# Seven-product pairs of hidden tiles: six a batch instead of four, with the first group and the stores reordered

## Chip, cores and metric

One Trainium2 chip, one core. Times are device microseconds (us) of the whole program: 729.22 is the median of 3 runs of the kernel before (729.04 to 730.83).

## What is computed

Eight sequences of 512 rows and 512 columns. Each uses one of eight experts, given by an index, for an MLP with exact GELU, a residual, a layer norm and a rotation of neighbouring columns:

```
h = gelu(x @ Wi[e] + bi[e])            # 512x512 @ 512x2048
o = h @ Wo[e] + bo[e]                  # 512x2048 @ 2048x512
r = o + x
y = (r - mean(r)) * rsqrt(var(r) + eps) * gamma[e] + beta[e]
out: columns (0,1) of every 4 turned by theta[b], columns (2,3) by phi[b]
```

All in float32.

## The kernel before

**Precision.** Every operand of a matmul is split into a rounded high part (ScalarE, a cast to fp32r) and a low part (VectorE, raw minus high), and a product is three matmuls: high x high, high x low, low x high. So ScalarE and VectorE touch every weight tile and every hidden tile: `high_w` (line 485) and `low_w` (666) for a weight tile of 1024 columns (512 of Wi, 512 of Wo), `activate` (491: GELU, then the cast h_high) and `low_h` (673) for a hidden tile.

**Batches and tiles.** A batch is one sequence. Batches 0 and 7 are written out, 1 to 6 are a hardware loop on every engine. A batch has 16 tiles of 128 hidden units. `sum_hidden` (306) makes a hidden tile in a bank of `h_bank` (12 matmuls, 512 wide: 4 chunks of the depth times 3). `add_tile` (414) adds the tile's share to the four row banks (12 matmuls, 512 wide). `close_rows` (427) adds the last two tiles row bank by row bank. Tiles 0 to 3 (a ring has `RING` = 4 slots) are made first; batch 0 makes them together in `first_group` (373), as data arrives.

**Pairs.** Tiles 4 to 11 are made in `PAIRS` = 4 pairs with seven products instead of eight (Winograd's form of Strassen's product). A pair is a 2x2 block product of halves: two tiles by two halves of the depth, times two halves of depth by two halves of the 512 rows. Each product is 6 matmuls, 256 wide (`product`, 318), so 42 narrow ones replace 24 wide ones. It needs

- four sums of weights: `sum_weights` (678), VectorE, four operations; `high_s` (512) and `low_s` (694) split them;
- four sums of x, once a batch: `sum_x` (698), four operations; `high_t` (519) and `low_t` (716) split them, each in two parts;
- copies on ScalarE between the products (`pair`, 529: the seed, `fifth`, `partial`) and two additions in the banks on VectorE, `upper_right` (722) and `lower_right` (729).

On the matrix engine a pair is `six_products` (350), the output share of an earlier tile, `fourth_product` (367), and another output share. Product 1 waits for the pair's first `w_low`, product 5 (the second in order) for s_low and t_low, the fourth for `lower_right`.

**Rows.** After a batch, its rows are taken from the banks with the residual (`take_row`, 736), squared on ScalarE (`square_rows`, 525), scaled with two tables and rotated on VectorE (`scale_rows`, 750; `rotate_rows`, 758), four row blocks each; GpSimd makes 1/sqrt of the variance (`make_rstd`). This is done during the next batch: the steps stand at fixed places between its casts (`late` in VectorE's `batch`, 814). The tables are gamma and beta times sine or cosine (`scale_tables`, 550; `make_shift`, 772), from angles that `reduce_angles` (782) and `sines` (544) prepare once, in batch 0.

**Order.** Every engine's order is written by hand and kept by semaphores. SP issues the loads (`load_batch`, 228): tile t + 4 as soon as `w_split` says that tile t is split, and the next batch's x rows ahead of tile 5's load. GpSimd's queue issues the stores of the finished rows (`finish_rows`, 942) and the bias that is added to the residual by DMA (`add_bias`, 948).

## Time and profile before

| | |
|---|---|
| median of 3 runs | 729.22 us |
| the profiled execution | 730.49 us |
| its span in the profile | 728.7 us |
| TensorE (PE) busy | 698.0 us, 96% of the span, 3659 matmuls |
| VectorE (DVE) busy | 518.0 us, 71% |
| ScalarE (ACT) busy | 430.5 us, 59% |
| GpSimd (POOL) busy | 89.6 us, 12% |
| mean granted clock of TensorE | 0.986 |

The share of busy time tells which engine is nearly always at work; what it stops for is read from the timeline, where a row has the start, the duration, the engine, the line, the operation and its tiles, and in square brackets how long the engine stood idle before it and what ended this. Matmuls overlap in the pipeline: each is shown some 0.28 us (256 wide) or 0.39 us (512 wide) long, while the next one starts 0.12 or 0.23 us later. So the cost of a stretch is the distance between starts.

### The profile page before, as it was taken

The page shows a single profiled execution, that of the slowest core. Times are in us where ns is not written, and L with a number is a line of the kernel's source. Part 1 is how long each engine was busy: PE and PEld are TensorE (multiplying, and loading weights), DVE is VectorE, ACT ScalarE, POOL GpSimd, SP SyncE. Part 2 cuts the span into 40 slices and gives each one's busy share as a digit, 9 for nine tenths or more (in the row PEclk, how much of TensorE's full clock was granted, in tenths as well). Part 3 has the DMA queues.
Part 4 walks back from the last instruction along what each step waited for, and adds up shares of the span by engine and source line. Part 5 has one row for each costly group of instructions (what it writes and reads, how often), then busy time and mean ns, then how long its engine had stood idle before and what let it go on. Part 6 is the DMA issues. An engine that isn't in the chain of part 4 may idle for free.

```text
span 728.7 us, 11238 instructions
## 1 busy us (share of the span) xinstructions
PE 698.0 (96%) x3659; PEld 596.7 (82%) x3659; DVE 518.0 (71%) x826; ACT 430.5 (59%) x668; POOL 89.6 (12%) x160
## 2 busy tenths in 40 slices
PE   8499999999999999999999999999999999999995
PEld 5398887898888888898888988889887898888884
DVE  4666567976689666895678847797667966688657
ACT  5456656656566665565765657655666656556661
POOL 0020001130010300102001200013001130023002
PEclk9889999999999999999999999999999999999998
DMA  6663335463543734537345463546435363345401
GB/s 206 228 148 116 96 114 193 147 160 116 172 176 127 158 130 146 190 111 173 121 152 188 129 158 103 170 174 151 151 126 192 128 163 119 122 173 146 144 1 58
DMA packets 35206, 105.20 MB, mean 144 GB/s; under 512 B 4082, under 2 KB 6258, under 8 KB 34162
## 3 DMA queue, kind: packets, MB, share of 16 engines
q1 hardware_dynamic: 28050, 88.69, 36.1%
q0 software_dynamic: 6848, 15.73, 10.2%
q10 hardware_dynamic: 288, 0.52, 0.2%
q8 instruction: 11, 0.18, 0.1%
q14 instruction: 9, 0.07, 0.0%
HBM read 96.54 MB, written 8.39 MB: 144 GB/s over the span
## 4 chain that ended last, share of the span: by engine, by line
PE 87%; DVE 4%; ACT 3%; DMA 2%; issue 1%; SPq 1%; POOL 1%; POOLq 0%; ACTq 0%; DVEq 0%
PE row_bank L302 14%; PE row_bank L303 14%; PE row_bank L304 14%; PE h_bank L323 8%; PE h_bank L302 8%; PE h_bank L304 8%; PE h_bank L303 8%; PE h_bank L325 7%; PE h_bank L324 7%; DMA w_raw<-weights_dram 2%; DVE s_low L696 1%; ACT squares L526 1%; ACT s_high L517 1%; ACT hidden L497 1%; DVE result L769 0%
## 5 line engine op out<-in xcount | busy, mean ns | idle before, releaser
L302 PE MATMUL row_bank<-w_high,h_high 128*128 128x512 f32 x504 | 197.0, 391 | 0.0
L303 PE MATMUL row_bank<-w_low,h_high 128*128 128x512 f32 x504 | 196.8, 390 | 0.0
L304 PE MATMUL row_bank<-w_high,h_low 128*128 128x512 f32 x504 | 196.0, 389 | 0.0
L670 DVE TENSOR_TENSOR w_low<-w_raw,w_high 128x1024 fp32r<-128x1024 f32 x122 | 140.8, 1154 | 51.0 <-ACT w_high L489 51.0
L489 ACT CAST w_high<-w_raw 128x1024 fp32r<-128x1024 f32 x122 | 121.2, 994 | 83.5 <-PE row_bank L304 83.5
L676 DVE TENSOR_TENSOR h_low<-hidden,h_high 128x512 fp32r<-128x512 f32 x126 | 87.2, 692 | 77.6 <-ACT h_high L500 77.2
L497 ACT ACTIVATE hidden<-h_bank,bias 128x512 f32<-128x512 f32 x128 | 87.6, 684 | 73.4 <-PE h_bank L304 53.8
L304 PEld LDWEIGHTS row_bank<-w_high,h_low 128*128 128x128 f32 x504 | 94.7, 188 | 20.2
L302 PEld LDWEIGHTS row_bank<-w_high,h_high 128*128 128x128 f32 x504 | 94.8, 188 | 18.3 <-DVE h_low L676 0.5
L303 PEld LDWEIGHTS row_bank<-w_low,h_high 128*128 128x128 f32 x504 | 94.8, 188 | 17.2
L302 PE MATMUL h_bank<-x_high,w_high 128*128 128x512 f32 x240 | 93.5, 390 | 0.6 <-DVE w_low L898 0.6
L304 PE MATMUL h_bank<-x_high,w_low 128*128 128x512 f32 x240 | 93.4, 389 | 0.0
L303 PE MATMUL h_bank<-x_low,w_high 128*128 128x512 f32 x240 | 93.4, 389 | 0.0
L500 ACT CAST h_high<-hidden 128x512 fp32r<-128x512 f32 x126 | 78.3, 621 | 4.0
L323 PE MATMUL h_bank<-t_high,s_high 128*128 128x256 f32 x192 | 55.8, 291 | 12.0 <-DVE s_low L696 12.0
L946 POOL DMA_DIRECT2D out_dram<-result x28 | 16.8, 600 | 368.0 <-DVE result L769 368.0
L325 PE MATMUL h_bank<-t_high,s_low 128*128 128x256 f32 x192 | 54.9, 286 | 0.0
L324 PE MATMUL h_bank<-t_low,s_high 128*128 128x256 f32 x192 | 54.8, 286 | 0.0
L302 PEld LDWEIGHTS h_bank<-x_high,w_high 128*128 128x128 f32 x240 | 45.0, 188 | 10.7 <-DVE x_low L663 1.0
L304 PEld LDWEIGHTS h_bank<-x_high,w_low 128*128 128x128 f32 x240 | 45.0, 188 | 9.4
L303 PEld LDWEIGHTS h_bank<-x_low,w_high 128*128 128x128 f32 x240 | 45.1, 188 | 9.2
L696 DVE TENSOR_TENSOR s_low<-w_sums,s_high 128x1024 fp32r<-128x1024 f32 x32 | 39.2, 1225 | 12.9 <-ACT s_high L517 12.9
(127 smaller groups left out, 1058.2 us busy)
## 6 DMA issues: line engine op xcount, KB each, us to landing
w_raw<-weights_dram SPq DMA_DIRECT2D x124, 512.0 KB, 3.4
x_residual<-x_rows_dram SPq DMA_DIRECT2D x8, 1024.0 KB, 5.9
x_residual<-params_dram POOLq DMA_DIRECT2D x32, 256.0 KB, 6.9
x_raw<-xT_dram SPq DMA_DIRECT2D x30, 256.0 KB, 4.2
out_dram<-result POOLq DMA_DIRECT2D x28, 256.0 KB, 2.5
param<-params_dram SPq DMA_DIRECT2D x8, 512.0 KB, 7.3
w_raw<-weights_dram SPq DMA_DIRECT2D x7, 256.0 KB, 5.1
out_dram<-result SPq DMA_DIRECT2D x4, 256.0 KB, 2.0
```

Of the source, the lines that this page charges most:

```text
L302: pe.matmul(bank, s_high, m_high, start=first, stop=False)
L303: pe.matmul(bank, s_high, m_low, start=False, stop=False)
L304: return pe.matmul(bank, s_low, m_high, start=False, stop=last)
L323: pe.matmul(out_half, w_hi, x_hi, start=not onto and k == 0, stop=onto, skip_group_check=onto)
L324: pe.matmul(out_half, w_hi, x_lo, start=False, stop=onto, skip_group_check=onto)
L325: mm = pe.matmul(out_half, w_lo, x_hi, start=False, stop=onto or k == KC // 2 - 1, skip_group_check=onto)
L489: act.copy(high[:, part], w_raw[:, t % RING, part]).then_inc(w_high_ready, 1)
L497: act.activation(hidden[:, slot, :], h_bank[:, sum_bank(t), :], ACT.Gelu, bias=bias[:, bass.ds(TILES * e + t, 1)]).then_inc(hidden_ready, 1)
L500: act.copy(high, hidden[:, slot, :]).then_inc(h_high_ready, 1)
L670: dve.tensor_tensor(low[:, part], w_raw[:, t % RING, part], as_f32(high[:, part]), ALU.subtract).then_inc(w_split, 1)
L676: dve.tensor_tensor(low, hidden[:, t % RING, :], as_f32(high), ALU.subtract).then_inc(h_split, 1)
L696: dve.tensor_tensor(s_low[:], w_sums[:], as_f32(s_high[:]), ALU.subtract).then_inc(s_split, 1)
```

## The change

- `PAIRS` is 6. `pairs_of(b)` gives 6 pairs to batches 0 to 6 and 4 to batch 7, so in the former tiles 4 to 15 are all made in pairs. The bank and the used part of a tile now depend on the batch.
- The splits of the sums of x move from the end of the batch before into the batch itself: ScalarE's `high_t` after tile 2, then `high_s`, and only then tile 3 is activated. `low_t` is split in two: its first part with `low_s` before tile 3's `low_h`, its second after it. The matrix engine waits for the second part only ahead of product 7.
- The late row steps of VectorE and the sums of the next x stand at the end of each pair, after the casts, instead of before `upper_right`.
- The tables are scaled in pairs 4 and 5 of the batch; `high_x` and `low_x` of the next batch follow the last pair.
- In batch 0 the output halves of tiles 0 to 3 are split two and two, the sums of x stand between, the loads of x for batch 1 stand before tile 7's load instead of tile 5's, the third output share is moved between products 1 and 5 of pair 0, and the angles are handled after pair 1.
- The stores are issued by SP, after the loads that follow tiles 4, 7, 11 and 15, each after a wait for `normalized`. GpSimd keeps the roots and the bias.

```diff
-PAIRS = 4
+PAIRS = 6
...
-        out_order = ((0,), (1, 2), (3,), ())
+        out_order = ((0, 1), (2, 3), (), ())
...
+        def pairs_of(b):
+            return PAIRS - LAG * copy_of(b)
+        def in_pair(b, t):
+            return RING <= t < RING + 2 * pairs_of(b)
...
+            def store(b, s):
+                sp.wait_ge(normalized, SB * b + s + 1)
+                sp.dma_start(out[b, s], result[:, s, :]).then_inc(stored, 16)
...
-                    if t == 1 and not last:
+                    if t == (RING - 1 if is_first(b) else 1) and not last:
                         sp.wait_ge(x_split, KC * (b + 1))
                         sp.wait_ge(x_sums_step, 4 * (b + 1))
...
                     load_tile(e, t + RING, t % RING)
+                    if former is not None and t in (4, 7, 11):
+                        store(former, (4, 7, 11).index(t))
...
             def six_products(b, q):
...
-                pe.wait_ge(t_split, 2 * (b + 1))
+                if is_first(b) and q == 0:
+                    add_tile(b, t - LAG)
+                pe.wait_ge(t_split, 2 * b + 1)
                 pe.wait_ge(s_split, n)
...
                 pe.wait_ge(partial_copied, n)
+                pe.wait_ge(t_split, 2 * b + 2)
                 product(LOWER, weights_summed(3), x_summed(3)).then_inc(seventh_summed, 1)
...
-                for q in range(PAIRS):
+                for q in range(pairs_of(b)):
                     six_products(b, q)
+                    if is_first(b) and q == 0:
+                        add_tile(b, LAG + 1)
+                        fourth_product(b, q)
+                        continue
                     add_tile(b, LAG + 2 * q)
                     fourth_product(b, q)
                     add_tile(b, LAG + 2 * q + 1)
-                for t in range(TILES - RING, TILES):
+                for t in range(RING + 2 * pairs_of(b), TILES):
...
             def pair(b, e, q, last):
...
+                if not last and q >= PAIRS - 2:
+                    scale_tables(b, (cosines if q == PAIRS - 2 else sines_,))
                 high_ahead(b, t + LAG)
                 activate(b, e, t + 1)
...
+                    if t == RING - 1:
+                        high_s(b, 0)
                     activate(b, e, t)
...
                     if t == LAG:
                         high_ahead(b, t + LAG)
-                high_s(b, 0)
-                if is_first(b):
-                    sines()
-                for q in range(PAIRS):
+                    if t == LAG:
+                        high_t(b)
+                for q in range(pairs_of(b)):
                     pair(b, e, q, last)
+                    if is_first(b) and q == 1:
+                        sines()
...
+                    if is_first(b) and t < LAG:
+                        sum_x(b, range(2 * t, 2 * t + 2))
+                    if t == RING - 1:
+                        low_t(b, 0)
+                        low_s(b, 0)
                     low_h(b, t)
...
-                if rows_left:
-                    rotate_rows(former, 1)
-                late = {0: (scale_rows, 2), 1: (rotate_rows, 2), 2: (scale_rows, 3), 3: (rotate_rows, 3)} if last else \
-                    {1: (scale_rows, 2), 2: (rotate_rows, 2)}
-                for q in range(PAIRS):
+                low_t(b, 1)
+                late = {0: (rotate_rows, 1), 1: (scale_rows, 2), 2: (rotate_rows, 2), 3: (scale_rows, 3),
+                        4: (rotate_rows, 3)}
+                for q in range(pairs_of(b)):
                     t = RING + 2 * q
-                    if q + 1 < PAIRS:
+                    if q + 1 < pairs_of(b):
                         sum_weights(b, q + 1)
-                    if not last:
-                        sum_x(b + 1, range(q, q + 1))
-                    if rows_left and q in late:
-                        step, s = late[q]
-                        step(former, s)
                     upper_right(b, q)
...
                     low_w(b, t + LAG)
                     low_h(b, t + 1)
+                    if rows_left and q in late:
+                        step, s = late[q]
+                        step(former, s)
+                    if not last and 0 < q < PAIRS - 1:
+                        sum_x(b + 1, range(q - 1, q))
+                    if is_first(b) and q == 1:
+                        reduce_angles()
```

How the instructions stand. SP's queue in batch 0, from the first weight load of 128x1024 (tile 4) on. Before:

```order
L226 ISA [waits w_split]
L226 DMA w_raw<-weights_dram 128x1024
L238 DMA x_raw<-xT_dram 128x512 [waits x_sums_step,x_split]
L238 DMA x_raw<-xT_dram 128x512 x3
L226 ISA [waits w_split]
L226 DMA w_raw<-weights_dram 128x1024
L226 ISA [waits w_split]
L226 DMA w_raw<-weights_dram 128x1024
```

With the change:

```order
L232 ISA [waits w_split]
L232 DMA w_raw<-weights_dram 128x1024
L232 ISA [waits w_split]
L232 DMA w_raw<-weights_dram 128x1024
L232 ISA [waits w_split]
L232 DMA w_raw<-weights_dram 128x1024
L248 DMA x_raw<-xT_dram 128x512 [waits x_sums_step,x_split]
L248 DMA x_raw<-xT_dram 128x512 x3
```

The load of tile 5, and that of tile 6, now go out ahead of the x loads of the next batch.

ScalarE in the loop (batches 1 to 6), from the squares behind tile 2 on (ISA and REGISTER_ALU rows are waits and address arithmetic). Before:

```order
L526 ACTIVATE squares,square_total<-rows,minus_mean 128x512
L509 ISA
L487 ISA [waits tile_used]
L489 CAST w_high<-w_raw 128x1024 [waits w_landed0]
L494 REGISTER_ALU
L497 ISA [waits hidden_summed]
L497 ACTIVATE hidden<-h_bank,bias 128x512
L500 CAST h_high<-hidden 128x512 [waits hidden_ready]
L526 ACTIVATE squares,square_total<-rows,minus_mean 128x512
L514 REGISTER_ALU
L517 CAST s_high<-w_sums 128x1024 [waits w_sums_step]
```

With the change:

```order
L548 ACTIVATE squares,square_total<-rows,minus_mean 128x512
L531 ISA
L509 ISA [waits tile_used]
L511 CAST w_high<-w_raw 128x1024 [waits w_landed0]
L545 CAST t_high<-x_sums 128x1024 [waits x_sums_step]
L544 ISA
L545 CAST t_high<-x_sums 128x1024 [waits x_sums_step]
L536 ISA
L539 CAST s_high<-w_sums 128x1024 [waits w_sums_step]
L516 REGISTER_ALU
L519 ISA [waits hidden_summed]
L519 ACTIVATE hidden<-h_bank,bias 128x512
```

The casts of the sums of x (t_high) are new in this place, and s_high stands ahead of tile 3's activation instead of behind its squares.

VectorE in the loop, from the rotation of the first row block on. Before:

```order
L769 SCALAR_TENSOR_TENSOR result<-direct,rstd,shift 128x512 [waits result_free,rstd_ready,rotated]
L676 TENSOR_TENSOR h_low<-hidden,h_high 128x512 [waits h_high_ready]
L695 REGISTER_ALU
L696 TENSOR_TENSOR s_low<-w_sums,s_high 128x1024 [waits s_high_ready]
L754 SCALAR_TENSOR_TENSOR direct<-rows,minus_mean,by_cosine 128x512 [waits normalized]
L754 SCALAR_TENSOR_TENSOR crossed<-rows,minus_mean,by_sine 128x512
L762 TENSOR_TENSOR direct<-direct,crossed 128x256 [waits scaled]
L762 TENSOR_TENSOR direct<-direct,crossed 128x256
L769 SCALAR_TENSOR_TENSOR result<-direct,rstd,shift 128x512 [waits result_free,rstd_ready,rotated]
L687 TENSOR_TENSOR w_sums<-w_raw 128x256 [waits w_landed3,w_landed2,s_split]
```

With the change:

```order
L781 SCALAR_TENSOR_TENSOR result<-direct,rstd,shift 128x512 [waits result_free,rstd_ready,rotated]
L730 ISA
L731 TENSOR_TENSOR t_low<-x_sums,t_high 128x1024 [waits t_high_ready]
L707 REGISTER_ALU
L708 TENSOR_TENSOR s_low<-w_sums,s_high 128x1024 [waits s_high_ready]
L688 TENSOR_TENSOR h_low<-hidden,h_high 128x512 [waits h_high_ready]
L766 SCALAR_TENSOR_TENSOR direct<-rows,minus_mean,by_cosine 128x512 [waits normalized]
L766 SCALAR_TENSOR_TENSOR crossed<-rows,minus_mean,by_sine 128x512
L730 REGISTER_ALU
L731 TENSOR_TENSOR t_low<-x_sums,t_high 128x1024 [waits t_high_ready]
L699 TENSOR_TENSOR w_sums<-w_raw 128x256 [waits w_landed3,w_landed2,s_split]
```

Tile 3's low part stands behind two casts of sums, a t_low stands behind the scale step, and the rotation of the second block has left this place.

## Rows read from the trace of the kernel before

**Rows 1.** Windows of all engines: length, busy (instructions) by engine, clock, DMA

```profile
31.30:43.50 12.20, 8.00 (x37) 7.74 (x38) 8.40 (x20) 3.52 (x8) 3.75 (x4) 0.51 0.74 220
43.50:108.40 64.90, 64.90 (x351) 56.31 (x350) 40.45 (x60) 40.31 (x59) 0.00 (x0) 1.00 0.37 112
```

**Rows 2.** Timeline of PE, batch 3: third and fourth pair, and the rest

```profile
321.97 0.28 PE L323 MATMUL h_bank<-x_high,w_high 128*128 128x256 f32 x1
...
326.27 0.40 PE L302 MATMUL row_bank<-w_high,h_high 128*128 128x512 f32 x1
...
332.48 0.28 PE L323 MATMUL h_bank<-x_high,w_high 128*128 128x256 f32 x1
...
342.99 0.39 PE L302 MATMUL h_bank<-x_high,w_high 128*128 128x512 f32 x1
...
370.19 0.39 PE L302 MATMUL h_bank<-x_high,w_high 128*128 128x512 f32 x1
```

**Rows 3.** Timeline of PE, batch 3: its start and its first pair

```profile
282.92 0.39 PE L302 MATMUL h_bank<-x_high,w_high 128*128 128x512 f32 x1
...
299.24 0.28 PE L323 MATMUL h_bank<-x_high,w_high 128*128 128x256 f32 x1
...
301.22 0.35 PE L323 MATMUL h_bank<-t_high,s_high 128*128 128x256 f32 x1 [1.12 <-DVE s_low L696]
...
311.37 0.39 PE L323 MATMUL h_bank<-x_high,w_high 128*128 128x256 f32 x1
```

**Rows 4.** Waits of PE: us in total, times, longest

```profile
PE h_bank L323 <- DVE s_low L696: 12.0, 8, 4.2
```

**Rows 5.** Timeline of PE, batch 0 and the start of batch 1

```profile
18.34 0.39 PE L302 MATMUL row_bank<-w_high,h_high 128*128 128x512 f32 x1
...
31.30 0.58 PE L323 MATMUL h_bank<-x_high,w_high 128*128 128x256 f32 x1 [7.02 <-DVE w_low L670]
...
108.38 0.39 PE L302 MATMUL h_bank<-x_high,w_high 128*128 128x512 f32 x1
```

**Rows 6.** Timeline of ACT, batch 3: ahead of pair 0, and the t_high casts

```profile
294.08 1.05 ACT L489 CAST w_high<-w_raw 128x1024 fp32r<-128x1024 f32 x1 [0.65 <-PE row_bank L304]
...
298.79 1.03 ACT L517 CAST s_high<-w_sums 128x1024 fp32r<-128x1024 f32 x1
...
349.59 1.99 ACT L523 CAST t_high<-x_sums 128x1024 fp32r<-128x1024 f32 x2
```

**Rows 7.** Timeline of DVE, batch 3: end of the first rotation

```profile
297.09 0.75 DVE L769 SCALAR_TENSOR_TENSOR result<-direct,rstd,shift 128x512 f32<-128x512 f32 x1
```

**Rows 8.** Timeline of DVE, batch 3: the third pair

```profile
321.72 0.42 DVE L687 TENSOR_TENSOR w_sums<-w_raw 128x256 f32<-128x256 f32 x1
...
325.75 0.43 DVE L726 TENSOR_TENSOR h_bank<-h_bank,partial 128x256 f32<-128x256 f32 x1 [0.42 <-PE h_bank L325]
...
330.30 1.23 DVE L670 TENSOR_TENSOR w_low<-w_raw,w_high 128x1024 fp32r<-128x1024 f32 x1 [0.38 <-ACT w_high L489]
...
332.15 0.69 DVE L714 TENSOR_TENSOR x_sums<-x_raw,x_sums 128x512 f32<-128x512 f32 x1
```

**Rows 9.** Timeline of SP's queue and of DVE, batch 0

```profile
19.48 1.76 SPq L238 DMA_DIRECT2D x_raw<-xT_dram  x4
21.43 10.31 SPq L226 DMA_DIRECT2D w_raw<-weights_dram  x4
...
28.55 0.42 DVE L687 TENSOR_TENSOR w_sums<-w_raw 128x256 f32<-128x256 f32 x1 [5.58 <-DMA w_raw<-weights_dram]
```

**Rows 10.** Timeline of DVE and ACT, batch 0: the angles

```profile
33.43 0.17 DVE L798 TENSOR_SCALAR turns<-angle 128x16 f32<-128x16 f32 x1
...
35.30 0.21 ACT L547 ACTIVATE sine<-turned 128x16 f32<-128x16 f32 x1 [2.81 <-DVE to_cos L811]
```

**Rows 11.** Timeline of PE, batch 7: its first pair

```profile
648.31 0.28 PE L323 MATMUL h_bank<-x_high,w_high 128*128 128x256 f32 x1
...
661.10 0.39 PE L323 MATMUL h_bank<-x_high,w_high 128*128 128x256 f32 x1
```

More of the change, by code:

```diff
@@ L258, in load_batch @@
                     load_tile(e_next, slot, slot)
+                if former is not None:
+                    store(former, SB - 1)
             e_first = sp.value_load(experts[0:1, 0:1], min_val=0, max_val=E - 1)
@@ L494, in activate @@
                 act.wait_ge(hidden_summed, TILES * b + t + 1)
-                if RING <= t < TILES - RING and t % 2 == 0:
+                if in_pair(b, t) and t % 2 == 0:
                     act.wait_ge(upper_right_ready, nth(b, (t - RING) // 2))
-                act.activation(hidden[:, slot, :], h_bank[:, sum_bank(t), :], ACT.Gelu,
+                act.activation(hidden[:, slot, :], h_bank[:, sum_bank(b, t), :], ACT.Gelu,
                                bias=bias[:, bass.ds(TILES * e + t, 1)]).then_inc(hidden_ready, 1)
@@ L940, in make_rstd @@
                     .then_inc(rstd_ready, 1)
-            def finish_rows(b, s):
-                make_rstd(b, s)
-                pool.wait_ge(normalized, SB * b + s + 1)
-                pool.dma_start(out[b, s], result[:, s, :]).then_inc(stored, 16)
             def add_bias(b):
@@ L957, in batch @@
                 if former is not None:
-                    for s in range(SB - 1):
-                        finish_rows(former, s)
+                    for s in range(SB):
+                        make_rstd(former, s)
                 add_bias(b)
-                if former is not None:
-                    finish_rows(former, SB - 1)
                 if former is None:
```

81 lines of the change are left out of this document (23 added, 58 removed).

## Prediction

> **What bounds the kernel now.** I read the chain of waits first, then the matrix engine's timeline, then the stretches in which that engine stands still, and last the vector and scalar engines in those stretches. The windows show the matrix engine (PE) busy in all 64.90 us from 43.5 to 108.4 at a granted clock of 1.00, while the 12.2 us before it ran at 0.51 and were busy in 8.00 [rows 1]. So PE sets the time, in two ways: by the number of its products, and by a few places where it stops. Batch 3 (282.92 to 370.19, 87.27 us) stands for the six middle batches, which have this period to within 0.03 us.
>
> Prices of PE, as distances between starts [rows 2]. From 342.99 to 370.19 lie ten blocks of twelve 512-wide matmuls (four hidden tiles, four output tiles, and 24 that close the rows), so a block is 27.20/10 = 2.72 us. The pair that starts at 321.97 has 36 of its 256-wide matmuls in 4.30 us (0.119 each, 0.72 for a product of six), and with its seventh product and its two output tiles it takes 332.48 - 321.97 = 10.51 us. The two plain tiles that it replaces, with the same two output tiles, are four blocks, 10.88 us.
>
> Stops of PE. The first pair of batch 3 takes 311.37 - 299.24 = 12.13 us instead of 10.51, above all because product 5 waits 1.12 us for s_low at 301.22 [rows 3]. This wait stands in every batch, eight times, 12.0 us in all, the longest 4.2 [rows 4]. The largest stop is in batch 0: PE reaches row_bank at 18.34 and resumes the hidden products only at 31.30, after 7.02 us of waiting for w_low; batch 1 starts at 108.38 [rows 5].
>
> **The change, part by part.** *More pairs.* Batches 0 to 6 get two pairs more: 7 x 2 x (10.88 - 10.51) = 5.2 us less on PE. Here the Trainium skill would say otherwise in size. By the timeline a pair's 42 narrow matmuls cost 42 x 0.119 = 5.01 us against 5.44 for the 24 wide ones, a gain of 0.43, of which 0.06 is lost again in the output tiles beside it [rows 2]. TensorE: Matmul & The Clock Gate (Back-to-back issue gap) gives N/2.4 + 2.5 ns at full clock, 109 and 216 ns for the two widths. By this formula the gain would be 24 x 216 - 42 x 109 = 0.60 us instead of 0.43, an estimate that would add 14 x 0.17 = 2.4 us to the saving. The rows have 119 and 227 and decide.
>
> *The first pair of a middle batch.* The scalar engine (ACT) now casts t_high and s_high before it activates tile 3. From batch 3: w_high of tile 4 starts at 294.08 (after the first output tile) and takes 1.05; the two t_high casts take 1.99, where they now stand at the end of the batch; s_high takes 1.03 [rows 6]. So s_high is ready at 294.08 + 1.05 + 1.99 + 1.03 - 0.1 = 298.0, against 299.8 now. The vector engine (DVE) ends the first rotation at 297.84 and needs then 1.15 each for t_low of the first two sums and for s_low [rows 7] (both have the form of the w_low at 330.30, 1.23 long [rows 8], and follow each other at 1.15): 300.15, plus 0.14 until PE moves. PE reaches product 5 at 299.96, so a wait of 0.3 us is left of 1.12. Behind s_low now stand on DVE tile 3's low part, a scale step (1.4) and the second t_low (1.15), ready near 303.4; the new wait in front of product 7 then comes at about 303.2, 0.2 us more. With 0.2 for restarts the pair takes 4.30 + 0.7 + 5.5 + 0.71 = 11.2 instead of 12.13: 0.9 us. ACT's tile 3 starts 1.1 us later than now; PE wants it only in this pair's second output tile, more than 6 us away, so nothing waits.
>
> *The later pairs.* At the end of pairs 1 to 4 DVE now has one scale or rotate step and one sum of x. Batch 3's pair at 321.97 has this same set today: from w_sums at 321.72 over the x sum, the rotation and the long part that begins with upper right at 325.75 to the next x sum at 332.15 [rows 8] DVE goes round in 10.4 us, of which 0.42 is idle ahead of upper right, and PE did not stop (10.51). I take 0 for it; its cover is that 0.42, and beyond it about 0.8 us that w_low of the next pair is early today (ready at 331.53, wanted at 332.48).
>
> *Tables.* The cosine table (two activations, 1.4 us) now stands in pair 4 before w_high of tile 14. Such a cast waits some 0.6 us for an output tile anyway (0.65 at 294.08 [rows 6]), so it moves back by 0.8 to 0.9 us, and w_low has just this. Cost 0 to 0.3 a batch; I take 0. The sine table in pair 5 takes the place of the s_high that isn't needed there. x_high and x_low at the batch's end lie beside 5.44 us of closing products. Batch total: 87.27 - 0.74 - 0.93 = 85.6. **Six middle batches: 6 x 1.67 = 10.0 us.**
>
> *Batch 0.* Today SP issues the four x loads at 19.48, before the load of tile 5 (21.43), and the sums of tile 5 start only when it has landed, at 28.55 [rows 9]. Moved ahead, tile 5's load goes out near 15.3, as soon as DVE has split tile 1's output half, and the x loads go before tile 7, for which nothing waits until about 28. So the w_low stop goes. Late next is this chain. PE: two output tiles from 18.34 to 23.8; product 1 (w_low of tile 4 is done at 23.8: output tile 0 ends 21.1, w_high 1.05, w_low 1.15) to 24.5; output tile 2, moved in here, to 27.3. Meanwhile ACT casts t_high (2.0) and s_high (1.0) after w_high, and s_low is done at 26.5, in time. Products to 30.9, output tile 3 to 33.65, product 4 to 34.4. Pair 1 now follows with no output tile between: it wants w_low of tile 6, which comes after upper right (30.8), activation and cast (1.3), s_high (1.0), w_high (1.0) and the two DVE casts (1.2 + 1.2), at 35.8, a new stop of 1.4. Pair 1 ends at 46.5. The angles stand behind it: from 33.43 to the sines at 35.30 they take 1.87 us [rows 10], ACT waits for them in front of the seed copy of pair 2, and I count 1.7. Then four pairs (42.0) and the closing (5.44): batch 1 starts at 95.7 instead of 108.38. **12.7 us**, of which 0.74 are the two pairs; the rest is waiting, and the half clock [rows 1] that came with it, since no stop longer than 2 us is left. Bounds: 8 if half of the old stop stays, 14.5 if neither new stop shows.
>
> *Stores* move from POOL's queue to SP's. SP waits for `normalized` ahead of the loads of tiles 9, 12 and the next batch; by the order of DVE each is signalled before the split that SP waits for next, except the first, right after tile 4's split. Nothing is queued behind it that is wanted within 5 us: 0. POOL adds the bias some 20 us earlier, beside pair 0's load of tile 9; 0, up to 0.3 a batch.
>
> *Last batch.* It keeps four pairs. Its first pair takes 661.10 - 648.31 = 12.79 [rows 11], more than the others because a scale step stands before upper right; that step moves behind: 11.2, **1.5 us** less, 0.1 being given to the rotation that now stands between the casts of tiles 13 and 14.
>
> Sum: 12.7 + 10.0 + 1.5 = 24.2 us. The profiled execution took 730.49 us for a span of 728.7, so it would take 706.3; the median of the runs shown is 1.27 below it: 729.22 - 24.2 = **705.0 us**.
>
> **The rivals.**
> *The s_low wait stays.* t_high's 2 us now stand ahead of s_high. If DVE is some 0.8 us later than I have it, the middle batches gain only the 0.74 of the pairs and the last nothing: 12.7 + 4.4 + 0 = 17.1, 712.1 us. For it: DVE does three more things in that place. Against: ACT is 1.8 us earlier. 0.12.
> *Batch 0 keeps a stop.* Tile 5 or tile 7 lands late, as tiles 4 to 7 and the x loads still go out within some 7 us, and the half clock comes with it: gain 8 instead of 12.7, 709.7 us. 0.12.
> *Slower: DVE becomes the bound of pairs 1 to 4.* Its round of 10.4 us in a 10.51 us pair has almost no slack, and 24 pairs now have it where 12 had. If a round took 12.0 (the late step now stands behind the last low part, which waits for ACT, where it used to fill the time in front of upper right), PE would lose 1.5 in each of 24 pairs, 36 us: 729.2 - 24.2 + 36 = 741 us. It decides from 24.2/24 = 1.0 us a pair, a round of 11.5. Against it: the whole set of work is already in the pair of rows 8. 0.04.
> *Small slips*: 0.3 us in each pair, by tables, bias and DVE together, 46 pairs, 14 us: 719 us. 0.03.
> *Everything goes better*: the new stops in batch 0 and pair 0 don't show, 14.5 + 12 + 1.6 = 28: 701 us or less. 0.04.
> *Narrow matmuls at half a wide one.* At 2.72/24 = 0.1133 us instead of 0.119 the 14 new pairs would save 42 x 0.0061 = 0.26 us each, 3.6 in all: 701.4 us. Rows 2 speak against it. 0.01. The Trainium skill's formula for the gap, above, is of this kind.
> *No change*: the new pairs stand in the changed program; only a cancelling of both signs could do it. 0.02.
>
> **How the numbers follow.** The forecast has 0.62 and spans 702 to 709. The range takes in the first two rivals and the better case: 701 to 713, with about 0.1 left out. Faster by over 0.3% (2.2 us, about what can be told from no change here): 0.93; same: 0.02; slower: 0.05.
>
> **What the new profile would show.** PE: batch 1 starts near 95.7; period of the middle batches 85.6; pair 0 at 11.2 with waits for s_low and t_low of 0.3 and 0.2 instead of 1.1; pairs 1 to 4 at 10.5; in batch 0 no w_low wait over 2 us, one of 1.4 in front of pair 1, one of 1.7 in front of product 2 of pair 2, and a clock of 1.00 after 20 us. It would be wrong if pairs 1 to 4 are longer than 10.8, if the s_low wait is still 1 us, or if the first 60 us still have a stretch at half clock.

## The result, and the profile after

The changed kernel takes 701.29 us, the median of 4 runs (700.81 to 701.77), against 729.21 us before (729.04 to 730.83); the ratio is 0.961, with a 95% interval of 0.960 to 0.963, so 27.9 us less. Run again later it took 701.31 us (ratio 0.962, 0.961 to 0.963). Forecast were 705.0 us and a range of 701 to 713; the ratio, applied to the 729.22 us that the forecast starts from, gives 700.9, just below the range. The span is 699.1 us, 29.6 less than the 728.7 before. The sign and nearly every mechanism were right; the gain was larger than forecast.

From the page of the changed kernel, the span, the busy times and the clock by fortieths of the span:

```profile
span 699.1 us, 12144 instructions
...
PE 688.0 (98%) x3911; PEld 602.8 (86%) x3911; DVE 560.4 (80%) x924; ACT 453.4 (65%) x724; POOL 92.8 (13%) x132
...
PEclk9999999999999999999999999999999999999999
```

PE is busy 98% of the span (96% before). The granted clock is at nine tenths or more of the upper level (2.4 GHz) in every fortieth of the span, and at 1.00 in the windows below; the stretch at 0.51 of [rows 1] is gone, as the windows of all engines show (columns as there):

```profile
17.90:43.50 25.60, 24.38 (x147) 21.69 (x146) 20.99 (x33) 17.43 (x26) 3.72 (x4) 1.00 0.86 259
43.50:94.70 51.20, 50.00 (x300) 44.46 (x299) 36.70 (x67) 34.01 (x55) 0.00 (x0) 1.00 0.32 106
```

Timeline of PE, batch 0: first output tile, pair 0, pair 1, pair 2, its second product, and the start of batch 1. They answer to [rows 5]:

```profile
17.92 0.39 PE L318 MATMUL row_bank<-w_high,h_high 128*128 128x512 f32 x1
...
23.36 0.28 PE L339 MATMUL h_bank<-x_high,w_high 128*128 128x256 f32 x1
...
35.26 0.39 PE L339 MATMUL h_bank<-x_high,w_high 128*128 128x256 f32 x1 [1.22 <-DVE w_low L682]
...
45.86 0.28 PE L339 MATMUL h_bank<-x_high,w_high 128*128 128x256 f32 x1
...
48.65 0.39 PE L339 MATMUL h_bank<-x_high,w_high 128*128 128x256 f32 x1 [1.20 <-ACT h_bank L554]
...
94.76 0.39 PE L318 MATMUL h_bank<-x_high,w_high 128*128 128x512 f32 x1
```

The stop of 7.02 us is gone; PE goes from the output tiles into pair 0 without waiting. Two small new stops stand where the prediction had them, before pair 1 and inside pair 2. Batch 1 starts at 94.76 (before 108.38, forecast 95.7).

The cause stands on SP's queue and on DVE in batch 0 (compare [rows 9]):

```profile
14.10 3.45 SPq L232 DMA_DIRECT2D w_raw<-weights_dram  x3
19.06 1.76 SPq L248 DMA_DIRECT2D x_raw<-xT_dram  x4
...
20.10 0.42 DVE L699 TENSOR_TENSOR w_sums<-w_raw 128x256 f32<-128x256 f32 x1
```

Tiles 4, 5 and 6 are asked for between 14.1 and 17.6, and the sums of weights run at 20.10 without a wait, 8.4 us earlier than before.

Timeline of PE in the middle batch that starts at 265.28 (compare [rows 3]): its start, pair 0, product 5, product 7, pair 1, the next batch:

```profile
265.28 0.39 PE L318 MATMUL h_bank<-x_high,w_high 128*128 128x512 f32 x1
...
281.60 0.28 PE L339 MATMUL h_bank<-x_high,w_high 128*128 128x256 f32 x1
...
282.54 0.38 PE L339 MATMUL h_bank<-t_high,s_high 128*128 128x256 f32 x1
...
285.60 0.39 PE L339 MATMUL h_bank<-t_high,s_high 128*128 128x256 f32 x1
...
292.62 0.28 PE L339 MATMUL h_bank<-x_high,w_high 128*128 128x256 f32 x1
...
350.53 0.39 PE L318 MATMUL h_bank<-x_high,w_high 128*128 128x512 f32 x1
```

A batch takes 85.25 us (before 87.27, forecast 85.6), pair 0 takes 11.02 (before 12.13, forecast 11.2). The list of PE's waits no longer has the row of [rows 4]. What is left is that product 5 comes 0.23 us later than its place in line and product 7 0.09 us; the matmul behind each of these two comes another 0.1 us late. DVE in the same batch, the two parts of t_low with s_low between:

```profile
280.13 1.21 DVE L731 TENSOR_TENSOR t_low<-x_sums,t_high 128x1024 fp32r<-128x1024 f32 x1
281.27 1.21 DVE L708 TENSOR_TENSOR s_low<-w_sums,s_high 128x1024 fp32r<-128x1024 f32 x1
...
284.33 1.21 DVE L731 TENSOR_TENSOR t_low<-x_sums,t_high 128x1024 fp32r<-128x1024 f32 x1
```

s_low is done 17.2 us into the batch and product 5 starts at 17.3; the prediction had 17.2 and 17.4.

At the program's end, PE's last matmul, and then DVE's last operation:

```profile
692.08 0.39 PE L320 MATMUL row_bank<-t_high,t_low 128*128 128x512 f32 x1
```

```profile
695.88 0.75 DVE L781 SCALAR_TENSOR_TENSOR result<-direct,rstd,shift 128x512 f32<-128x512 f32 x1 [0.16 <-DVE direct L774]
```

The span ends 7.02 us after that matmul; before it was 8.95 (719.75 to 728.7). The prediction has no term for this. So the 29.6 us of the span are:

| | measured | forecast |
|---|---|---|
| batch 0: start of batch 1, 108.38 to 94.76 | 13.6 | 12.7 |
| six middle batches: 6 x 2.01, by the starts of batches 1 and 7 | 12.1 | 10.0 |
| batch 7: start to last matmul, 87.76 to 85.80 | 1.96 | 1.5 |
| last matmul to the span's end, 8.95 to 7.02 | 1.9 | 0 |

### The profile page after: what moved, and what is told of

It is laid out like the page before. It is cut to its first block, busy times and chain, and to the rows that moved or that the text cites. A ratio compares the mean times of both kernels' runs of the same rounds, so it can differ in the third digit from the quotient of the medians.

```text
span 699.1 us, 12144 instructions
## 1 busy us (share of the span) xinstructions
PE 688.0 (98%) x3911; PEld 602.8 (86%) x3911; DVE 560.4 (80%) x924; ACT 453.4 (65%) x724; POOL 92.8 (13%) x132
## 4 chain that ended last, share of the span: by engine, by line
PE 88%; DVE 5%; issue 2%; ACT 2%; DMA 1%; SPq 1%; POOL 1%; POOLq 0%; ACTq 0%; DVEq 0%
PE row_bank L318 15%; PE row_bank L319 15%; PE row_bank L320 15%; PE h_bank L339 11%; PE h_bank L341 11%; PE h_bank L340 11%; PE h_bank L318 4%; PE h_bank L319 4%; PE h_bank L320 4%; DVE s_low L708 1%; ACT w_high L511 1%; DVE t_low L731 1%; DMA w_raw<-weights_dram 1%; DVE direct L774 1%; DVE result L781 0%
## 5 line engine op out<-in xcount | busy, mean ns | idle before, releaser
L339 PE MATMUL h_bank<-t_high,s_high 128*128 128x256 f32 x276 | 79.5, 288 | 0.5
L341 PE MATMUL h_bank<-t_high,s_low 128*128 128x256 f32 x276 | 78.0, 283 | 0.0
L340 PE MATMUL h_bank<-t_low,s_high 128*128 128x256 f32 x276 | 77.9, 282 | 0.0
L708 DVE TENSOR_TENSOR s_low<-w_sums,s_high 128x1024 fp32r<-128x1024 f32 x46 | 56.3, 1224 | 10.3 <-ACT s_high L539 10.3
L554 ACT COPY h_bank<-h_bank 128x256 f32<-128x256 f32 x46 | 16.4, 357 | 61.4 <-PE h_bank L341 61.4
L339 PEld LDWEIGHTS h_bank<-t_high,s_high 128*128 128x128 f32 x276 | 52.4, 190 | 2.8 <-DVE s_low L708 1.6
L339 PE MATMUL h_bank<-x_high,w_high 128*128 128x256 f32 x184 | 51.9, 282 | 2.4 <-DVE w_low L682 1.2
L340 PEld LDWEIGHTS h_bank<-t_low,s_high 128*128 128x128 f32 x276 | 52.5, 190 | 0.0
L341 PEld LDWEIGHTS h_bank<-t_high,s_low 128*128 128x128 f32 x276 | 52.4, 190 | 0.0
L341 PE MATMUL h_bank<-x_high,w_low 128*128 128x256 f32 x184 | 51.8, 282 | 0.0
```

The source lines that it names most:

```text
L339: pe.matmul(out_half, w_hi, x_hi, start=not onto and k == 0, stop=onto, skip_group_check=onto)
L340: pe.matmul(out_half, w_hi, x_lo, start=False, stop=onto, skip_group_check=onto)
L341: mm = pe.matmul(out_half, w_lo, x_hi, start=False, stop=onto or k == KC // 2 - 1, skip_group_check=onto)
L708: dve.tensor_tensor(s_low[:], w_sums[:], as_f32(s_high[:]), ALU.subtract).then_inc(s_split, 1)
```

## Experiments

The kernel before, run again beside each group of experiments, had medians of 729.8 to 730.4, so ratios are given; "distance" is the distance between the starts of middle batches.

**1. The loads of x first.** The changed kernel with the old place of the x loads in batch 0.

```diff
-                    if t == (RING - 1 if is_first(b) else 1) and not last:
+                    if t == 1 and not last:
```

> The changed kernel with one thing undone: in batch 0 the x loads of batch 1 stand ahead of tile 5's load again. My account (the order of these loads made most of batch 0's gain, and the half clock came only with the stop): tile 5 lands near 28, PE waits some 7 us for w_low in front of pair 0 and then runs the next products at half clock, so batch 1 starts 10 to 12 us later than the 94.8 of the changed kernel, 711 to 713 us. Rival (the gain of batch 0 comes from the other reorderings, the splits of x sums and the output share moved into pair 0, which cover the stop): at most 4 us later, 705 us.

712.7 us, ratio 0.976 (0.975 to 0.978). PE's stop is back in front of pair 0, and the windows show what followed it (the stop, the stretch behind it, the rest of batch 0):

```profile
32.48 0.58 PE L339 MATMUL h_bank<-x_high,w_high 128*128 128x256 f32 x1 [8.15 <-DVE w_low L682]
```

```profile
24.30:32.40 8.10, 0.03 (x1) 0.00 (x0) 2.63 (x6) 1.37 (x3) 0.00 (x0) 0.65 0.69 247
32.40:37.50 5.10, 5.02 (x16) 4.26 (x17) 5.07 (x9) 1.53 (x3) 0.00 (x0) 0.55 0.79 289
37.50:107.20 69.70, 66.36 (x406) 59.00 (x405) 47.29 (x83) 44.89 (x71) 3.73 (x4) 1.00 0.42 123
```

Batch 1 starts at 107.20, 12.4 us later, and the distance stays 85.25: without this line nearly all of batch 0's gain is lost. While PE stood for these 8 us the granted clock fell (0.65 on average in that window). The next 5 us had 0.55, which is nearly the lower of the two levels (1.2 GHz, 0.50), and the work there took that much longer; then it was 1.00 again.

**2. The loads alone.** The reverse: only this line in the kernel before.

```diff
-                    if t == 1 and not last:
+                    if t == (RING - 1 if is_first(b) else 1) and not last:
```

> The kernel before with this one edit: in batch 0 the x loads of batch 1 go out ahead of tile 7's load instead of tile 5's. My account: DVE splits tile 1's output half only at 19.9 here, so tile 5 lands near 24 instead of 28.5; the 7.0 us stop of PE falls to about 2.5, with it the half clock, and batch 1 starts 7 to 10 us earlier: 719 to 722 us. Rival (loads in another order don't help as long as DVE's x sums stand ahead of the output halves): 727 us or more.

724.74 us, ratio 0.993 (0.991 to 0.995). Less than expected: batch 1 starts at 102.68, a gain of 5.7. The timeline of PE shows why:

```profile
26.79 0.39 PE L323 MATMUL h_bank<-x_high,w_high 128*128 128x256 f32 x1 [2.06 <-DVE w_low L670]
...
32.64 0.56 PE L323 MATMUL h_bank<-t_high,s_high 128*128 128x256 f32 x1 [4.87 <-DVE s_low L696]
```

Pair 0 starts 4.5 us earlier, and s_low comes 4.5 us earlier too, but the stop for s_low in front of product 5 stays (4.2 us in the kernel before, 4.87 here). Between the low part of tile 4 and s_low, DVE still has both parts of t_low, the angles and tile 3's low part. The half clock did not go either. The stop for s_low and the stretch behind it (columns as in [rows 1]):

```profile
27.80:32.60 4.80, 0.00 (x0) 0.00 (x0) 4.45 (x14) 0.77 (x4) 0.00 (x0) 0.64 1.04 417
32.60:37.00 4.40, 4.36 (x24) 4.39 (x25) 2.09 (x5) 0.85 (x3) 0.06 (x1) 0.62 0.64 262
```

So the line is needed but not enough. The other 7 to 8 us of batch 0 need the rest of the change there: the new order around the first pair, and with 0.74 us the two pairs more.

**3. s_low behind tile 3.** In the changed kernel s_high goes back behind tile 3's activation and s_low behind its low part.

```diff
-                    if t == RING - 1:
-                        high_s(b, 0)
                     activate(b, e, t)
...
+                high_s(b, 0)
                 for q in range(pairs_of(b)):
...
                         low_t(b, 0)
-                        low_s(b, 0)
                     low_h(b, t)
+                    if t == RING - 1:
+                        low_s(b, 0)
```

> The changed kernel with s_high and s_low of pair 0 behind tile 3's activation and low part again (the t casts stay in front). My account: s_low is ready about 2.1 us later (activation and cast 1.3, squares 0.9), so each of the batches 1 to 7 has a wait of 2.3 us instead of 0.2 in front of product 5: 7 x 2 = 14 us, 715 us. Rival (the wait in pair 0 is covered by the output tiles around it, and the middle batches gained from the pairs): under 3 us, 704 us.

708.83 us, ratio 0.971 (0.969 to 0.973), distance 86.17. From the list of PE's waits:

```profile
PE h_bank L339 <- DVE s_low L707: 8.3, 8, 1.1
```

The wait of [rows 4] is back, about 1.0 us in each of 8 batches; the distance is 0.92 longer, all of it in the first 36 matmuls of pair 0. My 2 us a batch was too much.

**4. Five pairs** in batches 0 to 6 (tiles 14 and 15 plain).

```diff
-PAIRS = 6
+PAIRS = 5
...
-            return PAIRS - LAG * copy_of(b)
+            return 4 if copy_of(b) else PAIRS
```

with the plain tiles' casts, output tiles and the sine table behind the last pair.

> The changed kernel with five pairs instead of six in batches 0 to 6 (tiles 14 and 15 plain, the sine table between them). My account: a pair is worth 4 x 2.72 - 10.49 = 0.39 us, seven of them 2.7 us: 704.0 us. Rival 1 (a pair is worth what the Trainium skill's gap formula would make of it, 0.60 less 0.06, which would explain why more came out than forecast): 3.8 us, 705.1 us. Rival 2 (the sixth pair brings nothing since the end of the batch is crowded by tables and x casts): 701.3 us.

704.7 us, ratio 0.966 (0.965 to 0.968). Two neighbouring batches start at

```profile
353.16 0.39 PE L318 MATMUL h_bank<-x_high,w_high 128*128 128x512 f32 x1
...
438.82 0.39 PE L318 MATMUL h_bank<-x_high,w_high 128*128 128x512 f32 x1
```

and the distance is 85.62 to 85.66, so a pair is worth 0.38 us. By the rows it was 0.37. The Trainium skill, TensorE: Matmul & The Clock Gate (Back-to-back issue gap), has a formula for an isolated matmul that gives 109 and 216 ns for the two widths. By it a pair would be worth 0.54 us, an estimate; the measurement decides against it.

**5. The stores back on GpSimd**, in the changed kernel.

```diff
-                    if former is not None and t in (4, 7, 11):
-                        store(former, (4, 7, 11).index(t))
...
+            def finish_rows(b, s):
+                make_rstd(b, s)
+                pool.wait_ge(normalized, SB * b + s + 1)
+                pool.dma_start(out[b, s], result[:, s, :]).then_inc(stored, 16)
...
```

> The changed kernel with the stores of batches 0 to 6 issued by GpSimd again, each after its root, with the bias between the third and the fourth. My account: no matmul waits for a store, so the middle batches keep their period of 85.25 us. The end of the program, from the last matmul to the end of the span, is 7.0 us in the changed kernel and 8.95 in the kernel before; if the stores on GpSimd's queue make this difference, it returns: 703.2 us. Rival 1 (the stores have nothing to do with it): 701.3 us. Rival 2 (GpSimd's stores and descriptors slow VectorE in the pairs): period 85.5 or more, 703 us or more.

704.86 us, ratio 0.966 (0.964 to 0.967). The last matmul is at

```profile
693.70 0.39 PE L310 MATMUL row_bank<-t_high,t_low 128*128 128x512 f32 x1
```

and the span ends at 702.6, 8.9 us later: the old tail. Four of six distances stay within 0.04 of 85.25, two are longer (85.53 and 85.86). The tail (1.9 us) and these two (0.9) make most of the 3.5 us; the rest is the head, the time up to the first output tile, which varies from run to run (18.62 here).

**6. Late row steps before the upper right addition**, as before, with six pairs.

```diff
                         sum_weights(b, q + 1)
+                    if rows_left and q in late:
+                        step, s = late[q]
+                        step(former, s)
+                    if not last and 0 < q < PAIRS - 1:
+                        sum_x(b + 1, range(q - 1, q))
                     upper_right(b, q)
...
-                    if rows_left and q in late:
-                        step, s = late[q]
-                        step(former, s)
-                    if not last and 0 < q < PAIRS - 1:
-                        sum_x(b + 1, range(q - 1, q))
```

> The changed kernel with the late row step and the next sum of x ahead of upper right in every pair, as in the kernel before. Of the 2.02 us that a middle batch gained, 0.77 are two pairs and 0.92 the place of s_high and s_low; 0.33 are left. My account: this is what upper right paid for standing behind these steps in pair 0. With the rotation of block 1 (1.5 us) in front of pair 0's upper right the fourth product waits for lower right by 0.5 to 1.0 us, the other pairs keep 10.49: period 85.8 to 86.3, 705 to 709 us. Rival (the steps' place is free, as in the pairs of the kernel before that had them): 85.25, 701.3 us.

712.37 us, ratio 0.974 (0.973 to 0.976), worse than expected; distances alternate between 86.5 and 87.6 to 88.4. The longest wait of PE:

```profile
PE h_bank L339 <- DVE h_bank L745: 9.1, 10, 1.6
```

That is the fourth product waiting for the lower right addition, first in pair 0, and in every other batch in pair 1. DVE itself waited, in each of batches 1 to 7, for a load:

```profile
DVE w_sums L699 <- DMA w_raw<-weights_dram: 13.4, 7, 3.1
```

It is tile 9, for pair 2's sums. Its load follows the split of tile 5, which in this order comes 1.4 us later (24.5 instead of 23.1 us into the batch), some 1 us behind the first of GpSimd's bias DMAs, and takes 5.2 to 7.5 us to land; in the changed kernel it goes out just ahead of them and takes 3.3 to 5.0. Why the stop alternates was not tested.

**7. The sums' low parts first.** Both t_low and the first s_low right behind tile 4's low part, ahead of the rotation.

```diff
-                    if t == RING - 1:
-                        low_t(b, 0)
-                        low_s(b, 0)
...
                         low_w(b, t + LAG)
+                        low_t(b, 0)
+                        low_t(b, 1)
+                        low_s(b, 0)
                     if rows_left and t > 0:
...
-                low_t(b, 1)
```

> The changed kernel with VectorE's t_low (both parts) and s_low of pair 0 directly behind w_low of tile 4, ahead of the rotation of the first row block and of tile 3's low part. My account: the 0.52 us by which pair 0 is longer than 4.30 is the wait for s_low and t_low; s_low is then limited by s_high (14.0 + 1.05 after the batch's start) and done by 16.9, before PE wants it at 17.0, so pair 0 takes 4.30 to 4.40 and a batch 84.75 to 84.85: 7 x 0.45 = 3.1 us less, 698.2 us. Rival 1 (what is late next is upper right, since the same work now stands in front of it): the fourth product waits and nothing is gained, 701.3 us. Rival 2 (the 0.52 are the restarts of a new bank, not waits): no gain in pair 0's first products.

699.79 us, ratio 0.959 (0.958 to 0.960). The 36 matmuls of pair 0 take 4.37 us instead of 4.82, yet the distance is 85.02, only 0.23 shorter: half is given back, 0.10 in the rest of pair 0 (its fourth product takes 0.77 instead of 0.71) and 0.11 in pair 1, whose 36 matmuls take 4.40 instead of 4.30, as DVE now ends its w_low only at the moment when PE wants it. In this order the stops of pair 0 are thus worth 0.2 us a batch, not 0.5.

**8. The angles one pair earlier**, behind pair 0 on DVE.

```diff
-                    if is_first(b) and q == 1:
+                    if is_first(b) and q == 0:
                         reduce_angles()
```

> The changed kernel with the angles reduced on VectorE after pair 0 instead of after pair 1 of batch 0; ScalarE's sines stay after pair 1. My account: the stop of 1.36 us ahead of product 2 of pair 2 is ScalarE waiting for this chain; VectorE has the 1.9 us to spare in pair 1 (1.4 us idle ahead of upper right), so the stop falls to 0 to 0.3 and batch 1 starts 1.1 to 1.5 us earlier, near 93.4: 700.0 us. Rival (the chain only moves the wait to pair 1's upper right or to the table load): 701.3 us.

700.69 us, ratio 0.960 (0.958 to 0.961). The second stop of batch 0 is gone; from the first output tile to batch 1 PE takes 75.38 us instead of 76.84: 1.46 us.

**9. The changed kernel again**, unaltered.

> The changed kernel once more, unaltered, to have its time and its trace twice and on the same chip as the two kernels beside it. Expected 700.8 to 701.8 us, a distance between batches of 85.25, the first batch 1 product where batch 0 ends 76.8 us after the first addition into row_bank, and 7.0 us from the last matmul to the span's end. A theory by which the head start or a disturbed run made the gain larger than forecast expects another batch distance or another tail here.

701.31 us, distance 85.25, tail 7.1, the first output tile 76.83 us ahead of batch 1. Only the head differs: 18.25 instead of 17.92.

**10. The three improvements together.** Edits 7 and 8, and in batch 0:

```diff
+                early = is_first(b) and q == 0
+                if early:
+                    high_ahead(b, t + LAG)
                 if q + 1 < pairs_of(b):
                     high_s(b, q + 1)
...
-                high_ahead(b, t + LAG)
+                if not early:
+                    high_ahead(b, t + LAG)
```

and the same on DVE for low_w and low_s.

> The changed kernel with the three edits that took time off it: in every batch but the first the two sums of x and the low part of the first weight sums stand right behind tile 4's low part on VectorE, the angles' reduction of batch 0 stands one pair earlier (behind pair 0), and in batch 0's pair 0 tile 6's high and low parts stand ahead of the next weight sums' parts. If the three add: 701.3 - 7 x 0.23 - 1.4 (both measured, in the periods and at batch 1's start) - about 0.6 for what is left of the stop before pair 1 = 697.7, range 697 to 699; the wait for VectorE's w_low before pair 1 (1.2 us now) should be gone or under 0.6. The rival theory, that TensorE has hardly any slack in pair 1 of batch 0, so that the wait passes to the next operation (s_low, which the edit puts later), gives 698.3 to 700.

697.68 us (697.55 to 698.66), ratio 0.957 (0.955 to 0.958): the fastest of all, 3.6 us under the changed kernel. From pair 0 of batch 0 on, the list of PE's waits has one row left:

```profile
PE h_bank L339 <- DVE s_low L712: 0.3, 1, 0.3
```

The distance is 85.00. It is a new wait, in pair 1 of batch 0. Batch 0 gained 1.86 us from its first output tile on, 1.46 of it by the angles. The last edit took 1.1 us off the stop before pair 1; 0.5 came back around product 5 of pair 1, 0.3 of it in this row, and 0.24 in pair 2. So the rival has the mechanism right, while the time falls where the first theory had it.

**11. The stores alone.** In the kernel before, `store` on SP behind the loads of tiles 8, 11 and 15 and of the next batch's tile 3, and `finish_rows` taken from GpSimd, with nothing else edited. With `finish_rows` goes GpSimd's wait for the finished rows, which had stood ahead of the bias.

```diff
+                    if former is not None and t in (4, 7, 11):
+                        store(former, (4, 7, 11).index(t))
...
-                    for s in range(SB - 1):
-                        finish_rows(former, s)
+                    for s in range(SB):
+                        make_rstd(former, s)
                 add_bias(b)
-                if former is not None:
-                    finish_rows(former, SB - 1)
```

> The kernel before with one part of the change alone: the stores of the 28 finished row groups go out on SyncE, behind the loads of tiles 8, 11 and 15 and of the next batch's tile 3, instead of on GpSimd. Theory: what a store on GpSimd's queue costs is paid once, at the program's end, 1.9 us between the last result and the span's end (4.4 us in the kernel before, 2.5 in the changed kernel, 4.4 again where the stores are back on GpSimd). So the time falls by 1.9 us to 727.3 (726.5 to 728.2), the last matmul stands where it stood (719.7 within 0.5) and the span ends 7.0 us behind it instead of 8.95. Rival, my prediction's own term: the stores' queue costs nothing, 729.2, tail 8.95, and the shorter tail of the changed kernel comes from another part of the change (the order of the last batch's ends). A third: six batches give some tenths each, because the loads on SyncE or the rstd steps on GpSimd shift, so that batch distances leave 87.24 to 87.27.

734.77 us, ratio 1.007 (1.004 to 1.009): slower, by about 5 us. The six runs spread over 732.6 to 739.5, and the profiled one is the longest. In it the tail is as expected, 7.03 (730.57 to 737.6), but five of six distances are 88.2 to 90.0. From DVE's waits (one of the eight is batch 0's, of [rows 9]; the others are for tile 9's load, one in each of batches 1 to 7):

```profile
DVE w_sums L697 <- DMA w_raw<-weights_dram: 24.7, 8, 6.1
```

SP's issue of that load in the batch that starts at 464.0, GpSimd's bias DMAs, and DVE's wait:

```profile
488.53 12.59 SPq L226 DMA_DIRECT2D w_raw<-weights_dram  x3
```

```profile
486.77 3.62 POOL L957 DMA_DIRECT2D x_residual<-params_dram  x4 [5.65 <-DMA x_residual<-x_rows_dram]
```

```profile
495.94 0.43 DVE L697 TENSOR_TENSOR w_sums<-w_raw 128x256 f32<-128x256 f32 x1 [2.95 <-DMA w_raw<-weights_dram]
```

Without the stores GpSimd no longer waits for finished rows before it adds the bias. In the kernel before these DMAs went out 44 us into a batch, here 23, beside the load. Tile 9's load goes out 24.5 us into the batch in both kernels; it lands within 3.3 to 4.1 us there and within 5.5 to 8.3 us here.

**12. The same, with the bias held back.**

```diff
                         make_rstd(former, s)
+                    pool.wait_ge(normalized, SB * former + SB - 1)
                 add_bias(b)
```

> The run before with one wait added: GpSimd waits for the third finished row group before it issues the bias's four DMAs, as it does in the kernel before, where it stores that group first. In the run before the DMAs started once the residual had landed, in the pairs' stretch, and the load of tile 9 that was issued at 488.53 had still not landed when VectorE wanted it for the sums (VectorE waited 2.95 us at 495.94; in the kernel before the same sums waited for nothing). Theory: the 5 us that the stores' move cost this kernel come from that early bias, the stores themselves are cheaper on SyncE by the program's end alone. Then the batch distances return to 87.24 to 87.3, the tail stays 7.0 us, and the time is 727.3 us (726.5 to 728.5). Rival: the stores on SyncE hold the loads behind them up; then distances stay above 88 and the time is 731 or more.

728.52 us against 730.4, ratio 0.998 (0.997 to 0.999): 1.7 us less than before (0.9 to 2.4). Distances are 87.28 to 87.31 again, the tail stays 7.1. So the 5 us were the early bias, and the move of the stores in itself is worth the tail. The wait of SP's queue at the program's last line is 2.1 us in the kernel before and 0.2 in this one:

```profile
SPq L35 <- PEq L35: 2.1, 1, 2.1
```

```profile
SPq L35 <- PEq L35: 0.2, 1, 0.2
```

The view names PE, but PE's part of that line was over at 720.2 in the kernel before. The instructions of the last line show whose was not: GpSimd's closing DRAIN, first in the kernel before, then in the changed kernel (durations in ns, then the start):

```profile
L35 POOLq DRAIN  x1: 5777/5777/5777, 722.7 to 722.7; - x1
```

```profile
L35 POOLq DRAIN  x1: 3494/3494/3494, 695.0 to 695.0; - x1
```

In the kernel before it ends at 728.46, and only then do the other engines run their last instruction (728.6), while SP had reached its own end at 726.6. In the changed kernel it ends at 698.5, 0.4 us before SP gets there (698.9). So the DRAIN is 2.28 us shorter, 0.4 of that is hidden behind SP, and 1.9 is the tail. It takes 5.77 to 5.78 us in the three kernels with 28 stores and 32 bias DMAs on GpSimd, and 3.49 us in all those with the 32 bias DMAs alone, experiment 12 among them.

## Why the prediction was right or wrong

**The number of products: right.** Two pairs more were to give 0.74 a batch; five against six pairs gives 2 x 0.38, and the trace 0.77.

**Batch 0: right in mechanism, 0.9 short.** The load order removes the stop (experiment 1), together with the order of the first pair (experiment 2); the half clock goes only when both stops, for w_low and for s_low, are gone. Both new stops came: 1.4 forecast and 1.37 measured before pair 1 (35.26 against the 33.17 + 0.72 at which the fourth product ends), 1.7 and 1.36 in pair 2 (48.65 against 47.29). Of the 0.9, 0.34 is the angles' stop; 0.42 is the head, which started the first output tile at 17.92 in this run and at 18.34 before. It stood at 18.25 in the repeat and moved between 17.9 and 19.4 over all the traces, in kernels of both orders. So this part is luck and not the change.

**The middle batches: 2.01 where I had 1.67.** Pair 0 gained 1.11 for my 0.93: the step "with 0.2 for restarts the pair takes 4.30 + 0.7 + 5.5 + 0.71" held too much, the waits and restarts together measure 0.52 (4.82 against 4.30): 0.23 and 0.09 for the waits that were put at 0.3 and 0.2, and 0.2 for restarts. And pair 1, which I set equal to the later ones without looking, took 10.60 before and 10.50 now, 0.10 more. Pairs 2 and 3 gave 0.03. Of the 1.11, the first 36 matmuls of pair 0 gave 0.83 (5.65 to 4.82), and the rest of the pair 0.28: in the kernel before its output share and fourth product were longer, as upper right stood behind a row step. Experiment 3 shows that the place of s_high and s_low is the cause of the first part (undone, these matmuls take 5.75); experiment 6, which puts the row steps back, has the 0.10 of pair 1 again and a stop of 1 us in front of pair 0's fourth product. DVE did not become the bound: pairs 1 to 4 take 10.49 to 10.50.

**The last batch** gave 1.96 for 1.5: 1.79 in pair 0 (12.79 to 11.00, forecast 11.2), 0.12 in pair 1 as in the other batches, and the 0.1 set aside for the rotation did not show.

**The stores: the step that failed.** I wrote "Nothing is queued behind it that is wanted within 5 us: 0", a sum over queues in the middle of the program, and did not follow GpSimd's queue to the program's end. There the move is worth 1.9 us: the tail is 8.9 us in each of the kernels with stores on GpSimd (the one before, experiments 2 and 5) and 7.0 to 7.3 in each with them on SP, and experiment 12 moves them alone, with the bias held in its place. In the kernel before, 2.1 us of this stood in plain sight, as SP's wait at the last line; I read PE's waits and not SP's. What GpSimd does in that time is its closing DRAIN, 5.78 us with the stores and 3.49 without. Why the DRAIN is longer behind more DMAs no run here shows.

**The bias "beside pair 0's load of tile 9; 0"** came out at 0 (with the bias at 51.6 us, in experiment 5, most distances are the same 85.25), but for a reason that I did not have: luck. Put into the kernel before, this cost 5 us (experiments 11 and 12). In the changed one the late row steps have left the place before `low_w` of tile 5, so that tile 9's load goes out 1.4 us earlier, at 23.1, just ahead of the bias and 5.8 us before DVE wants it. Experiment 6 takes this away, and DVE waits for tile 9 in batches 1 to 7. The bias still slows a load, but another one: tile 10's, issued at 27.1, takes 6.7 to 8.1 us instead of 3.2 to 3.5, and DVE wants it only at 39.5. I had costed the two edits apart, each at nothing; the second one covers the first. Experiment 6 with the bias held back was not run, so how much of its wait is the bias stays an inference from these landing times.

**The range** ended at 701, the value for "everything goes better", because it was made of the terms that I had: 28.1 us at best. The three terms that the sum did have measured 27.7 together, inside that; the tail, which no term named, carried the gain past it. The profiled execution took 700.97 us, where the sum against its own time said 706.3: 0.9 (batch 0) + 2.1 (middle batches) + 0.45 (last batch) + 1.9 (tail) = 5.4 us. So the stores are the term put at nothing, and the middle batches, six times 0.34, the largest that was mis-sized; with either of the two right the time would have lain within the range.

## What to carry to other kernels

Follow an engine whose work is moved to both ends of the program: here the last matmul and the last result against the span's end, the waits of every queue at the program's last line, and the closing instruction of each engine there showed 1.9 us that no busy time shows. A view that names a releaser can name the wrong one; look at which engine was still at work. When waits are removed from a queue, ask what now runs earlier and beside which load; two edits that each cost nothing can be free only together. When a stop falls away, look at the whole stretch behind it as well: half of what experiment 7 saved in the first products of pair 0 was wanted back behind them and in the next pair.

## What the runs showed of the hardware

- Stores issued by GpSimd made the end of this program 1.9 us longer than the same stores issued by SP (8.9 us from the last matmul in three traces, 7.0 to 7.3 in eleven). GpSimd's DRAIN on the program's last line took 5.8 us in those three and 3.5 us in the eleven.
- Four bias DMAs of 256 KB, which add to their destination, beside a tile's load of 512 KB: VectorE, which waited for the load, went on 7.4 us after its issue (488.53 to 495.94), while the profile's page has 3.4 us for the median of such loads in the kernel before. In the changed kernel the load issued 3 to 4 us behind the first of them took 6.7 to 8.1 us; where they went out only 51.6 us into the batch (experiment 5), the same load took 3.2 to 3.5 us.
- In and behind a stop of 8.15 us (experiment 1) the granted clock was 0.65 and then, for 5 us, 0.55; in and behind one of 4.87 us that came one product after another of 2.06 (experiment 2) it was 0.64 and then, for 4.4 us, 0.62; each time it was 1.00 afterwards. Around stops of 1.2 us (the changed kernel) it stayed at 1.00.
